# A four-layer cross-attention kernel: the joints between its stages reordered, and the third attention's last two units normalized by GpSimd

### What does this kernel compute?

```python
# layer 0: attention over x and context, + residual, rmsnorm, gelu MLP, + residual
# layer 1: grouped attention (32 heads of 8), + residual, layernorm
# layer 2: two attentions (16 heads of 128), each after a layernorm, + residual
h = _layer_norm(x, ln_mlp_scale, ln_mlp_offset)
h = jax.nn.gelu(h @ w_fc1 + b_fc1, approximate=False) @ w_fc2 + b_fc2     # second MLP
x = x + h
# layer 3: layernorm (ln1), q = h @ q_w + q_b, attention of 16 heads of 16 with softmax
#          over the 64 context rows, + residual, layernorm (ln2), third MLP, + residual
...
```

### Which lines change?

- MLPs: the first up tile of a half does all products with the high input part first. In the first MLP the last normalization comes before VectorE's second low-part subtraction, and the second input half is split one tile sooner. In the second and third the warm-up products fall from three to none and one, and VectorE splits the first input half before the last residuals.
- Third attention: the first four blocks are transposed inside the second MLP, the queries are computed by halves, the block-diagonal keys are spread by ScalarE instead of GpSimd, and the values are spread by VectorE inside the second MLP. The third MLP's up weights are loaded and split ahead of the attention. Warm-up products there go, but for the three ahead of the first transpose of probabilities.
- The last two units of the third attention leave LATE: GpSimd normalizes them.

```diff
@@ -340,7 +340,7 @@
                 shiftcount.append(shiftcount[-1] + 1)
 
 
-        LATE = [base[name] + n + i for name, n in (("1", len(units1)), ("3", NQ)) for i in (-2, -1)]
+        LATE = [base["1"] + len(units1) + i for i in (-2, -1)]
 
         def group0(g):
             return g // NC, g % NC
...
@@ -480,8 +480,6 @@
                     ps, filled = take_wide((key, half), drains, among)
                     for j in range(4):
                         q = 4 * half + j
-                        if key == ("ln", 5) and q >= 6:
-                            idle_products(ps[:, 512 + j * P:512 + (j + 1) * P], 6, P)
                         if ready:
                             ready(q)
                         for c in range(NC):
...
@@ -509,20 +507,22 @@
 
                 def up(half, fp):
                     ps, filled = take_wide(("up", n, half, fp), 2)
-                    if n and half == 0 and fp == 0:
-                        idle_products(ps, 3)
+                    if n == 2 and half == 0 and fp == 0:
+                        idle_products(ps, 1)
                     pe.wait_ge(x_split, 2 * (2 * n + half) + 1)
                     if half == 0 and fp == 0:
                         pe.wait_ge(w_split, 4 * n + 2)
-                    for j in range(2):
+                    terms = [(j, kc, i) for j in range(2) for kc in range(NC) for i in range(3)]
+                    if fp == 0:
+                        terms = [x for x in terms if x[2] < 2] + [x for x in terms if x[2] == 2]
+                    for j, kc, i in terms:
                         f = 2 * fp + j
-                        for kc in range(NC):
-                            for i, (pw, px) in enumerate(PARTS):
-                                if fp == 0 and j == 0 and kc == 0 and px == 1:
-                                    pe.wait_ge(x_split, 2 * (2 * n + half) + 2)
-                                m = mm(ps[:, j * 512:(j + 1) * 512], w1[pw][:, kc, f * P:(f + 1) * P],
-                                       xparts[px][:, kc, half * 512:(half + 1) * 512],
-                                       start=kc == 0 and i == 0, stop=kc == NC - 1 and i == 2)
+                        pw, px = PARTS[i]
+                        if fp == 0 and i == 2 and j == 0 and kc == 0:
+                            pe.wait_ge(x_split, 2 * (2 * n + half) + 2)
+                        m = mm(ps[:, j * 512:(j + 1) * 512], w1[pw][:, kc, f * P:(f + 1) * P],
+                               xparts[px][:, kc, half * 512:(half + 1) * 512],
+                               start=kc == 0 and i == 0, stop=kc == NC - 1 and i == 2)
                     m.then_inc(filled, 1)
 
                 def down(q):
...
@@ -557,6 +557,8 @@
                     up(1, fp)
                 for q in range(NQ // 2, NQ, 2):
                     down(q)
+                    if n == 1 and q == NQ // 2:
+                        norm_turn(5, (0,))
 
             def project(layer, q, w, aokeys):
                 ps, filled = take_narrow(("proj", layer, q))
...
@@ -939,16 +941,25 @@
             mlp(1, 4)
 
 
-            norm_turn(5)
+            def queries3(half):
+
+                ps, filled = take_wide(("q", 3, half), 2)
+                pe.wait_ge(*wide.empty((("ln", 5), half)))
+                for c in range(NC):
+                    for kc in range(NC):
+                        m = mm(ps[:, c * 512:(c + 1) * 512], w3[0][:, kc, c * P:(c + 1) * P],
+                               actT[:, kc, half * 512:(half + 1) * 512], start=kc == 0, stop=kc == NC - 1)
+                m.then_inc(filled, 1)
+
             pe.wait_ge(load["w3"], 32)
-            queries(3, w3[0], ("ln", 5))
+            queries3(0)
+            norm_turn(5, (1,))
 
             def scores3(q):
                 ps, filled = take_wide(("S", base["3"] + q), among=SCORES)
+                if q % 4 == 0:
+                    pe.wait_ge(*wide.empty(("q", 3, q // 4)))
                 if q == 0:
-                    idle_products(ps, 2)
-                    pe.wait_ge(*wide.empty(("q", 3, 0)))
-                    pe.wait_ge(*wide.empty(("q", 3, 1)))
                     pe.wait_ge(kbd_ready, 4)
                 for c in range(NC):
                     m = mm(ps[:, c * 512:(c + 1) * 512], qT[:, c, qoff(q)], kbd3[:, c, q // 2, :, :],
...
@@ -970,13 +981,15 @@
             for step in range(-3, NQ + 2):
                 if step + 3 < NQ:
                     scores3(step + 3)
+                if step == -2:
+                    queries3(1)
                 if 0 <= step < NQ:
                     turn_probs(base["3"] + step)
                 if 0 <= step - 1 < NQ:
                     values3(step - 1)
                 if step >= 2:
                     project(4, step - 2, w3[1], [("ao", 3, step - 2)])
-                if step == NQ:
+                if step == NQ - 1:
                     norm_turn(6, (0,), SCORES)
             mlp(2, 6)
 
...
@@ -1108,9 +1121,10 @@
             sp.dma_start(*halves(mlp_load(1, 0), t["L2_xattn_w_fc1"])).then_inc(load["mlp2"], 16)
             sp.dma_start(*halves(mlp_load(1, 1), t["L2_xattn_w_fc2"])).then_inc(load["mlp2"], 16)
 
+            sp.wait_ge(*wide.full(("up", 1, 1, NF // 2 - 1)))
+            sp.dma_start(*halves(mlp_load(2, 0), t["L3_xattn_fc_w"])).then_inc(load["mlp3_up"], 16)
             sp.wait_ge(*narrow.full(("down", 1, NQ - 1)))
-            sp.dma_start(*halves(mlp_load(2, 0), t["L3_xattn_fc_w"])).then_inc(load["mlp3"], 16)
-            sp.dma_start(*halves(mlp_load(2, 1), t["L3_xattn_proj_w"])).then_inc(load["mlp3"], 16)
+            sp.dma_start(*halves(mlp_load(2, 1), t["L3_xattn_proj_w"])).then_inc(load["mlp3_down"], 16)
             for q in range(NQ):
                 sp.wait_ge(*narrow.empty(("down", 2, q)))
                 sp.dma_start(out.rearrange("b (h p) d -> p (b h) d", p=P)[:, q, :], xB[:, q, :]).then_inc(stored, 16)
...
@@ -1166,6 +1180,15 @@
                     last = nc.scalar.activation(kbd1[:, c, :, h, :], kT1[:, c, :].rearrange("p (b k) -> p b k", b=B),
                                                 ACT.Identity, scale=head8[:, h:h + 1])
                 if part % 4 == 3:
+                    last.then_inc(kbd_ready, 1)
+
+            def spread_keys3():
+
+                act.wait_ge(*narrow.full(("proj", 3, NQ - 1)))
+                for c in range(NC):
+                    for h in range(8):
+                        last = nc.scalar.activation(kbd3[:, c, :, h, :], kT3[:, c, :].rearrange("p (b k) -> p b k", b=B),
+                                                    ACT.Identity, scale=head16[:, h:h + 1])
                     last.then_inc(kbd_ready, 1)
 
             def mlp(n, func, b1, turned):
...
@@ -1192,6 +1215,8 @@
                             norm_turned(*turned, (1,))
                         if n == 0:
                             spread_keys1(i)
+                        if n == 1 and i == 4:
+                            spread_keys3()
 
             def probs_turned(u):
                 key = ("T", u)
...
@@ -1386,8 +1411,20 @@
             attend2(1)
             norm_turned(4, "L2_ln_mlp_scale", "L2_ln_mlp_offset", (0,))
             mlp(1, ACT.Gelu, "L2_b_fc1", (4, "L2_ln_mlp_scale", "L2_ln_mlp_offset"))
-            norm_turned(5, "L3_ln1_w", "L3_ln1_b")
-            queries(3, "L3_q_b")
+            def queries3(half):
+
+                key = ("q", 3, half)
+                act.wait_ge(*wide.full(key))
+                for c in range(NC):
+                    evac(qT[:, c, half * 512:(half + 1) * 512], wide_ps[:, wide.slot(key), c * 512:(c + 1) * 512],
+                         wide, key, bias=column("L3_q_b", c))
+
+            norm_turned(5, "L3_ln1_w", "L3_ln1_b", (0,))
+            for chunk in range(2):
+                act.wait_ge(load["mlp3_up"], 16)
+                mlp_high(nc.scalar.copy, 2, chunk).then_inc(w_high, 1)
+            queries3(0)
+            norm_turned(5, "L3_ln1_w", "L3_ln1_b", (1,))
             for step in range(-2, NQ + 2):
                 if step >= 2:
                     key = ("ao", 3, step - 2)
...
@@ -1399,9 +1436,11 @@
                     probs_turned(base["3"] + step)
                 if step + 2 < NQ:
                     exp(base["3"] + step + 2)
-                if 4 <= step < 8:
-                    act.wait_ge(load["mlp3"], 32)
-                    mlp_high(nc.scalar.copy, 2, step - 4).then_inc(w_high, 1)
+                if step == -2:
+                    queries3(1)
+                if 4 <= step < 6:
+                    act.wait_ge(load["mlp3_down"], 16)
+                    mlp_high(nc.scalar.copy, 2, step - 2).then_inc(w_high, 1)
                 if step == NQ + 1:
                     norm_turned(6, "L3_ln2_w", "L3_ln2_b", (0,))
             mlp(2, ACT.Gelu_apprx_tanh, "L3_fc_b", (6, "L3_ln2_w", "L3_ln2_b"))
...
@@ -1477,16 +1516,20 @@
                     if half:
                         dve.wait_ge(*narrow.full(("down", n, NQ // 2 - 1)))
                     for fp in range(NF // 2):
```

(66 more changed lines are left out.)

### What does the profiler show before the change?

One profiled execution on the slowest core, in us unless ns is written; L12 is line 12 of the kernel. 1 busy time (PEld: TensorE's weight loads), 2 busy tenths in 40 slices (PEclk: granted clock), 3 DMA queues, 4 the chain that ended last, 5 costly groups with the idle time before them and its releaser, 6 DMA issues.

```text
span 736.0 us, 11839 instructions
## 1 busy us (share of the span) xinstructions
PE 673.1 (91%) x4348; PEld 482.2 (66%) x4348; DVE 490.3 (67%) x848; ACT 363.0 (49%) x963; POOL 311.5 (42%) x306
## 2 busy tenths in 40 slices
PE   8889999998997987799999999999989999977898
PEld 7655655577963554577647777764766897445698
DVE  6465678656469999747465765527597774798544
ACT  2144454546425877456565436647641422585411
POOL 5034375424057888374043655005256123583100
PEclk9999999999999999999999999999999999998999
DMA  6977664000050000153410002230000003000000
GB/s 202 243 189 197 155 193 102 1 30 1 1 203 26 1 1 2 54 176 123 137 57 0 2 1 88 84 115 0 1 1 0 1 2 115 0 1 1 1 29 29
DMA packets 41011, 47.24 MB, mean 64 GB/s; under 512 B 5794, under 2 KB 35067, under 8 KB 40955
## 3 DMA queue, kind: packets, MB, share of 16 engines
q1 hardware_dynamic: 39784, 45.47, 20.6%
q10 hardware_dynamic: 1170, 1.02, 0.6%
HBM read 38.24 MB, written 8.13 MB: 63 GB/s over the span
## 4 chain that ended last, share of the span: by engine, by line
PE 61%; DVE 25%; ACT 5%; issue 3%; POOL 3%; DMA 2%; ACTq 0%; SPq 0%; DVEq 0%; POOLq 0%
PE narrow_ps L542 9%; PE wide_ps L523 8%; PE wide_ps L907 7%; PE narrow_ps L929 6%; PE wide_ps L849 6%; PE wide_ps L890 4%; PE narrow_ps L729 4%; DVE mx L1505 3%; DVE scoresb L1501 3%; PE wide_ps L575 3%; PE wide_ps L877 3%; DVE sums L1525 2%; DVE region L1660 2%; DVE mx L1587 2%; DVE wstream_r L239 1%
## 5 line engine op out<-in xcount | busy, mean ns | idle before, releaser
L1785 POOL TENSOR_TENSOR rstd<-veps,mhalf 128x1 f32<-128x1 f32 x56 | 33.1, 592 | 166.1 <-DVE veps L1429 159.9
L1809 POOL TENSOR_TENSOR probs<-scoresb,rcp 128x1024 f32<-128x1024 f32 x36 | 70.2, 1949 | 26.9 <-DVE rcp L1530 26.8
L1128 ACT ACTIVATE probsT<-wide_ps 128x1024 f32<-128x1024 f32 x40 | 41.1, 1028 | 64.9 <-PE wide_ps L575 64.8
L542 PE MATMUL narrow_ps<-wstream_r,hidden 128*128 128x256 f32 x576 | 70.8, 284 | 0.3 <-DVE xB L1457 0.3
L542 PEld LDWEIGHTS narrow_ps<-wstream_r,hidden 128*128 128x128 f32 x576 | 70.3, 191 | 1.1 <-DVE xB L1457 0.5
L523 PE MATMUL wide_ps<-xq_r,wstream_r 128*128 128x512 f32 x192 | 63.7, 414 | 3.0 <-DVE xq_r L1469 3.0
L575 PEld LDWEIGHTS wide_ps<-ident,probs 128*128 128x128 f32 x320 | 37.7, 146 | 42.1 <-issue 39.4
L575 PE MATMUL wide_ps<-ident,probs 128*128 128x128 f32 x320 | 44.2, 284 | 20.5 <-POOL probs L1809 16.2
L1587 DVE TENSOR_REDUCE mx<-wide_ps 128x2 f32<-128x640 f32 x64 | 49.3, 817 | 19.3 <-PE wide_ps L663 19.2
L849 PE MATMUL wide_ps<-scoresb_r,probs_r 128*128 128x256 f32 x256 | 54.2, 295 | 6.5 <-DVE wstream_r L1641 4.2
L907 PE MATMUL wide_ps<-region,actT 128*128 128x512 f32 x128 | 57.3, 595 | 1.4 <-ACT scoresb L1267 1.4
(11 more groups left out here) (202 smaller groups left out, 1586.5 us busy)
## 6 DMA issues: line engine op xcount, KB each, us to landing
wstream<-in_L_xattn_wk SPq DMA_DIRECT2D x8, 512.0 KB, 3.8
wstream<-in_L_xattn_wv SPq DMA_DIRECT2D x8, 512.0 KB, 4.7
wstream<-in_L_xattn_wo SPq DMA_DIRECT2D x8, 512.0 KB, 3.9
qrow<-qscratch SPq DMA_DIRECT2D x16, 192.0 KB
xq<-in_wqT SPq DMA_DIRECT2D x6, 512.0 KB, 4.9
kscratch<-kparts SPq DMA_DIRECT2D x8, 320.0 KB, 2.4
qscratch<-qparts SPq DMA_DIRECT2D x8, 256.0 KB, 3.6
wstream<-in_L_xattn_mlp_w SPq DMA_DIRECT2D x4, 512.0 KB, 4.2
```

What stands on the lines that cost most here:

```text
L542: m = mm(ps[:, 0:D], hidden[:, ph, f, qoff((q + i) % 4)], w2[pw][:, f, :], start=f == 0 and part == 0, stop=f == NF - 1 and part == 2)
L1128: nc.scalar.activation(dst, src, ACT.Identity, **kw).then_inc(ring.drained[ring.slot(key)], 1)
L1785: g.tensor_tensor(rstd[:, q:q + 1], veps[:, q:q + 1], mhalf[:], ALU.pow).then_inc(rstd_ready, 1)
L1809: g.tensor_tensor(probs[:, u % 2, :].rearrange("p (h k) -> p h k", h=16), s3, rcp[:, u % 3, :].unsqueeze(2).broadcast_to([P, 16, T]), ALU. ...
```

### How fast was the old version?

| what | value |
|---|---|
| TensorE busy (matmul) | 673.1 us, 91% |
| VectorE, ScalarE, GpSimd busy | 490.3, 363.0, 311.5 us |
| entry of the second MLP (563 to 570 us): TensorE clock | 0.76 of full |
| third attention (640 to 677 us): VectorE busy, TensorE busy, clock | 33.95 of 37 us, 28.22 of 37 us, 0.91 |
| entry and first half of the third MLP (677 to 701 us): TensorE busy, clock | 20.51 of 24 us, 0.93 |
| VectorE split of the second MLP's first input half | 0.68 us high part, 1.64 us low part |
| an up tile (12 products of 512 columns) at full clock, second MLP | 569.24 to 572.16 and 572.95 to 575.77 us |
| warm-up products at the edges of the third attention | 1.50, 1.50, 1.88, 2.74 us, and 2.74 us ahead of each of the two MLPs |

### Did it help?

The kernel now needs 4.0% less time.

The changed kernel takes 708.93 us (median of four runs, 707.26 to 709.96), against 738.8 us for four runs of the kernel before (732.71 to 741.57): a ratio of 0.9604, 95% interval 0.9535 to 0.9673. Thirteen later runs of the kernel before have a median of 736.8 us, and seven others 736.23 us. The profiled execution took 709.47 us, its span is 707.7 us: 28.3 us less than the 736.0 us before.

A forecast was written before the change was run, and what follows sets the result against it. TensorE, busy 91% of the span, was taken to bound the kernel; only waits, warm-ups and half clock at joints could go. Terms 3 + 6 + 6 + 4 + 5 = 24 us, 22 kept of 741: 719 us, range 711 to 729.

The forecast's parts named there:

- First MLP: First MLP: most of TensorE's 2.2 us wait for the last row block's normalization goes, about 3 us with slower products behind.
- Second MLP's entry: Joint into the second MLP: earlier input split and low terms last in the tile gain 3.5 + 2.7, about 6 us.
- Third attention's entry: Before the first scores: half the queries fill the wait, 5.4 us of warm-ups go; about 8 us, 2 returned, 6 net.
- Third attention's end: Transposes of probabilities: VectorE loses 2 x 1.23 us of normalizing and 2 x 1.22 of weight split; gain 4 us.
- the two slow gaps: Third attention's end: transposes 5.25 and 6.7 us apart, where VectorE was full and normalized, against 4.2 us before.
- Third MLP's entry: Joint into the third MLP: same gain as the second's, less about 1 us for last normalizations after the split; 5 us.
- The feared opposite outcome: At the joints: in-order queues wait, TensorE falls to half clock, all gains return; near 743 us (within 1%: 0.06).

### Why the prediction fell short of the measured gain

The main cause of the 28 us is the order of work where two stages join: what TensorE needs next is now made first, and independent work fills what is left of the wait. Three reorderings carry it, each put back alone:

- VectorE splits the input of the second and the third MLP ahead of the last residuals and normalizations. With nothing but this put back, the kernel took 721.35 us instead of 708.93, and the entries of these two MLPs were together 12.9 us longer.
- TensorE computes the queries of the third attention by halves, one of them ahead of the last transposes. With the queries computed whole again the kernel took 718.18 us, that entry 7.3 us longer.
- VectorE splits the third MLP's up weights ahead of the attention. With this back among the attention's last units the kernel took 715.16 us, that stretch 3.95 us longer.

Whether the three add up exactly was not tried. Step by step:

- First MLP, forecast 3 us because the last normalization runs ahead of a subtraction: it gained 2.8 us; the wait fell from 2.2 to 0.4 us. The size fits; this part was not tried by itself.
- Second MLP's entry, forecast 6 us (3.5 of wait, 2.7 of a tile at half clock): 6.7 us. With the input split put back the wait was 3.50 us and the tile ran at half clock again. Right.
- Third attention's entry, forecast 6 us net, 8 gained up to the first scores and 2 returned behind them: up to the first scores it gained 8.7 us (13.92 to 5.24), and 2.3 came back, 6.4 net. Right in size. But the deleted warm-up products, counted as 5.4 us of those 8 (their rows add up to 4.88), are not a source of their own: with all the warm-up products that the change removes taken out of the kernel before, and nothing else, it took 738.15 us against 736.8. What ended the waits stayed where it was.
- Third attention's end, forecast 4 us, half of it from normalizing probabilities on GpSimd instead of VectorE: 2.7 us. Half of this reason was wrong. With VectorE normalizing again the way from the fourth-last transpose of probabilities to the third MLP's first tile is 0.7 us shorter, and the kernel at 710.74 us is not told apart from the changed one. GpSimd's product takes 1.95 us where VectorE's takes 1.23, and TensorE waits for it. The first of the two slow gaps, put down to VectorE's normalizing, ended on GpSimd's product already in the kernel before; it was 5.25 us and stayed 5.26. The gain came from the weight split leaving, in the two gaps behind it (6.71 to 5.25 and 5.06 to 3.85 us).
- Third MLP's entry, forecast 5 us: 4.80 us up to its first tile and 2.92 behind, 7.7 us. This step failed, as the term most mis-sized. 1 us was taken off for the last normalizations, which now follow the split, but TensorE did not wait for them at the transposes inside the first half. And two waits were not counted. TensorE had 4.57 us, not 3.5, between its last projection and that first tile (2.74 of it warm-up products, of which 1.02 us stay). And it waited 0.94 us for ScalarE ahead of the last value products, where transposes now run. With the input split put back late, the wait ahead of this tile is 4.71 us.
- The sum was 24 us, and the stretches it names gained 26.3. The forecast of 719 us missed by 10: 2 us were held back from the sum for no row at all; 2.2 because it started from 740.97 us, a median of three runs, where four give 738.8 (4.2 by the later 736.8); 2.3 in the terms; and 3.6 outside them, 1.96 of which lie ahead of the change and the rest between the traced executions and the medians. The kernel before spreads over 10 us (732.7 to 742.9), the changed one over 3: part of this miss is chance.
- The feared opposite outcome, engines waiting on one another in their fixed order and TensorE at half clock at each joint, did not come at the MLP entries: the granted clock is 1.00 over both first tiles, against 0.72 before. VectorE idled 2.0 us for ScalarE's evacuation ahead of the third MLP, off the path. At the third attention's end half clock stayed: the granted clock is 0.76 from 636.5 to 650.9 us, where the same stretch before had 0.82.

The 1.96 us ahead of the first changed instruction are no effect of the change. Such stretches differ between executions: a stretch of unchanged code in layer 1 (208.76 to 303.51 us in the kernel before) took between 92.1 and 95.8 us in the eight traces.

### What carries over to other kernels?

Where two stages join, list what the next stage's first product needs, and put exactly that first in the list of the engine that makes it; statistics and splits for later rows go behind it. Independent work (here half of the queries) belongs in the wait. Deleting warm-up products gained nothing here by itself, while what ended the waits stayed. Ask of every helper operation on the fullest engine whether it can run in an earlier stage.

### What did the runs show of the hardware?

- Warm-up products did not keep the clock up. Before the second MLP, 2.74 us of them left gaps of 0.88 and 0.94 us, and the granted clock over the first tile was 0.72. Without them the gaps were 3.50 and 0.92 us, the clock 0.70, and the tile took 5.6 instead of 5.5 us.
- Half clock (1.2 GHz) also came after short waits between short bursts. In the kernel before TensorE waited 2.56, 1.70 and 2.23 us, and from 666.3 to 671.4 us its granted clock was 0.50. With the queries computed whole it waited 1.70 and 2.23 us, and the clock was 0.50 from 607.2 to 611.0 us. In the changed kernel it waited 2.56 and 1.39 us, and the clock was 0.51 from 643.0 to 647.0 us and 0.50 from there to 649.9.
- VectorE's weight split (two SBUF inputs) and GpSimd's normalization slowed each other in turn: with the split back among the last units, GpSimd's product took 2.88 us instead of 1.95, then VectorE's next instruction 1.98 instead of 0.41. The Trainium skill, "SBUF — State Buffer", section "Who interferes with whom", says that a VectorE instruction with two SBUF inputs contends with a GpSimd instruction that reads SBUF, and that the ports they share are "an exclusive lock". The first pair agrees: VectorE's split still ran for 1.13 us after GpSimd's row began (647.30 to 648.43 us), and that row took 0.93 us longer.
